# A shifted-window transformer block: image rows move whole, and the four engines take a new order

### What does this kernel compute?

```python
x = jnp.transpose(x, (0, 2, 3, 1))                     # B=16, H=W=56, C=192
shortcut = x
xs = jnp.roll(_ln(x, norm1_g, norm1_b), (-3, -3), axis=(1, 2))
xw = windows_of_7x7(xs)                                # (B*64, 49, 192)
q, k, v = split_heads(xw @ qkv_w.T + qkv_b)            # 6 heads of 32
attn = softmax(einsum('bhnd,bhmd->bhnm', q * SCALE, k) + rpb + mask)
out = einsum('bhnm,bmhd->bnhd', attn, v) @ proj_w.T + proj_b
x = shortcut + jnp.roll(image_of(out), (3, 3), axis=(1, 2))
h = gelu(_ln(x, norm2_g, norm2_b) @ fc1_w.T + fc1_b)
x = x + h @ fc2_w.T + fc2_b
return jnp.transpose(x, (0, 3, 1, 2))
```

### What was edited?

Each tile now moves as whole rows in one transfer (4 transfers per pair, 8 at the lower edge, where there were 8 and 16). The tiles of x and of the output therefore hold unshifted columns, and GpSimd's copy into windows and its last addition each become three instructions: seven windows, the left four columns of the last window, and its right three columns, which wrap round. Beside that the step lists of TensorE, ScalarE, VectorE and GpSimd are new, and so are most PSUM banks. The arithmetic is the same. The new lists of the other engines follow the same pattern as TensorE's and are left out, but for GpSimd's.

```diff
-PAIR_MOVES, EDGE_MOVES = 16 * 8, 16 * 16
+PAIR_MOVES, EDGE_MOVES = 16 * 4, 16 * 8
-CUT = W - SHIFT
+FULL, LAST = W - WS, W - (WS - SHIFT)
...
-        ORDER = [("pt", 2, 2, 2), ("f", 6, 1, 3), ("f", 7, 6, 3), ("qk", 1, 7, 1), ("o", 0, 1, 2),
-                 ("o", 1, 2, 2), ("pt", 3, 3, 2), ("qk", 2, 5, 1), ("f", 8, 6, 3), ("qk", 3, 7, 1),
-                 ("f", 9, 4, 3), ("v", 0, 3, 1), ("f", 10, 5, 3), ("pt", 4, 4, 2), ("pt", 5, 6, 2),
-                 ("f", 11, 5, 3), ("pt", 6, 7, 2), ("o", 2, 3, 2), ("o", 3, 4, 2), ("pt", 7, 6, 2),
-                 ("v", 1, 5, 1), ("xt", 0, 0, 0), ("pj", 0, 2, 2), ("xt", 1, 1, 0), ("xt", 2, 6, 0),
-                 ("r", 0, 7, 3), ("pj", 1, 3, 2), ("s", 0, 2, 1), ("s", 1, 4, 1), ("ql", 0, 7, 1),
-                 ("pj", 2, 2, 2), ("ql", 1, 4, 1), ("yt", 0, 0, 2), ("yt", 1, 5, 2), ("v", 2, 2, 1),
-                 ("yt", 2, 7, 2), ("yt", 3, 3, 2), ("r", 1, 1, 3), ("xt", 3, 4, 0), ("r", 2, 2, 3),
-                 ("ny", 0, 5, 2), ("s", 2, 0, 1), ("s", 3, 7, 1), ("ny", 1, 3, 2), ("ny", 2, 6, 2),
-                 ("v", 3, 2, 1), ("nt", 0, 5, 0), ("nt", 1, 4, 0), ("f", 0, 1, 2), ("f", 1, 7, 2),
-                 ("f", 2, 0, 2), ("s", 4, 5, 1), ("s", 5, 3, 1), ("f", 3, 6, 2), ("qk", 0, 2, 0),
-                 ("f", 4, 4, 2), ("pt", 0, 5, 1), ("nt", 2, 3, 0), ("pt", 1, 7, 1), ("f", 5, 6, 2)]
+        ORDER = [("f", 1, 2, 3), ("f", 2, 5, 3), ("f", 3, 0, 3), ("ny", 2, 3, 3), ("pt", 0, 7, 2),
+                 ("pt", 1, 6, 2), ("nt", 2, 2, 1), ("f", 4, 4, 3), ("qk", 0, 5, 1), ("pt", 2, 0, 2),
+                 ("pt", 3, 1, 2), ("o", 0, 6, 2), ("o", 1, 7, 2), ("qk", 1, 4, 1), ("f", 5, 3, 3),
+                 ("f", 6, 0, 3), ("f", 7, 2, 3), ("v", 0, 5, 1), ("qk", 2, 3, 1), ("f", 8, 1, 3),
+                 ("pt", 4, 0, 2), ("pt", 5, 2, 2), ("f", 9, 4, 3), ("pt", 6, 6, 2), ("xt", 0, 5, 0),
+                 ("o", 2, 0, 2), ("o", 3, 1, 2), ("pj", 0, 7, 2), ("f", 10, 2, 3), ("pt", 7, 6, 2),
+                 ("xt", 1, 7, 0), ("f", 11, 4, 3), ("r", 0, 2, 3), ("pj", 1, 4, 2), ("s", 0, 1, 1),
+                 ("s", 1, 0, 1), ("pj", 2, 5, 2), ("qk", 3, 2, 1), ("v", 1, 7, 1), ("yt", 0, 6, 2),
+                 ("yt", 1, 4, 2), ("ql", 0, 3, 1), ("ql", 1, 0, 1), ("yt", 2, 1, 2),
+                 ("yt", 3, 5, 2), ("xt", 2, 2, 0), ("r", 1, 7, 3), ("xt", 3, 0, 0), ("v", 2, 3, 1),
+                 ("s", 2, 7, 1), ("s", 3, 6, 1), ("r", 2, 4, 3), ("ny", 0, 2, 2), ("ny", 1, 5, 2),
+                 ("v", 3, 6, 1), ("nt", 0, 1, 0), ("nt", 1, 4, 0), ("s", 4, 0, 1), ("s", 5, 3, 1),
+                 ("f", 0, 7, 2)]
...
-                            image = tensor[b + par, c0:c1, row * W:(row + rows) * W].rearrange(
-                                "c (r w) -> c r w", w=W)
-                            yield image[:, :, SHIFT:W], tile[:, r, 0:CUT]
-                            yield image[:, :, 0:SHIFT], tile[:, r, CUT:W]
+                            yield (tensor[b + par, c0:c1, row * W:(row + rows) * W],
+                                   tile[:, r, :].rearrange("c r w -> c (r w)"))
...
+            def pieces(wins, rows):
+                wins = wins[:, :].rearrange("p (w r c) -> p w r c", w=NW, c=WS)
+                yield (wins[:, 0:NW - 1], rows[:, :, SHIFT:SHIFT + FULL]
+                       .rearrange("p r (w c) -> p w r c", c=WS))
+                yield (wins[:, NW - 1:NW, :, 0:WS - SHIFT], rows[:, :, LAST:W].unsqueeze(1))
+                yield (wins[:, NW - 1:NW, :, WS - SHIFT:WS], rows[:, :, 0:SHIFT].unsqueeze(1))
...
             def to_windows(t, i, slot):
...
-                pool.tensor_copy(xw[:, :].rearrange("p (w r c) -> p w r c", w=NW, c=WS),
-                                 xs[:, :, :].rearrange("p r (w c) -> p w r c", c=WS)
-                                 ).then_inc(xw_ready, 1)
+                for wins, cols in pieces(xw, xs):
+                    last = pool.tensor_copy(wins, cols)
+                last.then_inc(xw_ready, 1)
...
             def finish(m, i, slot):
...
-                pool.tensor_tensor(dst[:, :, :].rearrange("p r (w c) -> p w r c", c=WS),
-                                   x1[:, :].rearrange("p (w r c) -> p w r c", w=NW, c=WS),
-                                   b_fc2_sb[:, part:part + 1].unsqueeze(2).unsqueeze(3)
-                                   .to_broadcast([128, NW, WS, WS]), ALU.add).then_inc(out_ready, 1)
+                for wins, cols in pieces(x1, dst):
+                    last = pool.tensor_tensor(cols, wins, b_fc2_sb[:, part:part + 1].unsqueeze(2)
+                                              .unsqueeze(3).to_broadcast(list(wins.shape)), ALU.add)
+                last.then_inc(out_ready, 1)
```

More of the change, by code:

```diff
@@ L590, in iteration @@
                 u, m, r = t - 1, t - 2, t - 3
+                if has(r):
+                    hidden(r, 1)
+                    hidden(r, 2)
+                    hidden(r, 3)
+                    to_channels_2(r, 2)
+                if has(m):
+                    turn_probs(m, 0)
+                    turn_probs(m, 1)
+                if has(u):
+                    to_channels_1(u, 2)
+                if has(r):
+                    hidden(r, 4)
+                if has(u):
+                    queries_keys(u, 0)
                 if has(m):
                     turn_probs(m, 2)
+                    turn_probs(m, 3)
+                    attend(m, 0)
+                    attend(m, 1)
+                if has(u):
+                    queries_keys(u, 1)
                 if has(r):
+                    hidden(r, 5)
                     hidden(r, 6)
                     hidden(r, 7)
+                if has(m):
+                    attend(m, 2)
+                    attend(m, 3)
                 if has(u):
[L597 to L603, removed]
+                    values(u, 0)
                     queries_keys(u, 2)
@@ L606, in iteration @@
                     hidden(r, 8)
-                if has(u):
-                    queries_keys(u, 3)
+                if has(m):
+                    turn_probs(m, 4)
+                    turn_probs(m, 5)
                 if has(r):
                     hidden(r, 9)
-                if has(u):
-                    values(u, 0)
+                if has(m):
+                    turn_probs(m, 6)
+                if has(t):
+                    to_tokens_1(t, 0, slot)
+                if has(m):
+                    attend(m, 4)
+                    project_a(m, 0)
                 if has(r):
@@ L615, in iteration @@
                 if has(m):
-                    attend(m, 3)
-                    turn_probs(m, 4)
-                    turn_probs(m, 5)
+                    turn_probs(m, 7)
+                if has(t):
+                    to_tokens_1(t, 1, slot)
                 if has(r):
@@ L648, in iteration @@
                 if has(u):
-                    queries_keys_45(u, 1)
+                    queries_keys(u, 3)
+                    values(u, 1)
                 if has(m):
@@ L653, in iteration @@
                 if has(u):
-                    values(u, 2)
+                    queries_keys_45(u, 0)
+                    queries_keys_45(u, 1)
                 if has(m):
@@ L657, in iteration @@
                     to_tokens_2(m, 3, slot)
+                if has(t):
+                    to_tokens_1(t, 2, slot)
                 if has(r):
@@ L661, in iteration @@
                     to_tokens_1(t, 3, slot)
+                if has(u):
+                    values(u, 2)
+                    scores(u, 2)
+                    scores(u, 3)
                 if has(r):
@@ L684, in iteration @@
                 if has(m):
[L685 to L697, removed]
+                    hidden(m, 0)
             for t in range(0, PAIRS + 3):
@@ L825, in iteration @@
                 u, m, r = t - 1, t - 2, t - 3
[L826 to L834, removed]
+                if has(m):
+                    values_hi(m, 3)
+                    exponent(m, 3)
                 if has(u):
                     normed_hi_1(u, 0)
-                    normed_hi_1(u, 1)
                 if has(m):
-                    values_hi(m, 3)
-                    exponent(m, 2)
-                    exponent(m, 3)
+                    load_table(m, 1)
                 if has(r):
@@ L844, in iteration @@
                     activate(r, 1)
+                if has(u):
+                    normed_hi_1(u, 1)
+                if has(r):
                     activate(r, 2)
-                    activate(r, 3)
-                if has(u):
-                    queries_keys_hi(u, 0)
                 if has(m):
@@ L851, in iteration @@
                 if has(r):
-                    activate(r, 4)
-                    activate(r, 5)
+                    normed_hi_2(r, 2)
                 if has(m):
                     probs_hi(m, 1)
+                if has(r):
+                    activate(r, 3)
+                    activate(r, 4)
                 if has(u):
+                    queries_keys_hi(u, 0)
                     normed_hi_1(u, 2)
```

(211 more changed lines are left out.)

50 lines of the change are left out of this document (removed).

### Where does the old version spend its time?

The page is one execution under the profiler, slowest core; times in us unless marked ns, Lnnn a source line. Parts: engine busy times, 40 slices in busy tenths (PEclk is TensorE's granted clock), DMA queues, the critical chain, the costliest instruction groups (busy, mean ns, idle before and its releaser), DMA issues.

```text
span 3225.1 us, 139592 instructions
## 1 busy us (share of the span) xinstructions
PE 2961.1 (92%) x56368; PEld 2056.0 (64%) x56368; DVE 2716.9 (84%) x7078; ACT 2207.5 (68%) x4478; POOL 1880.4 (58%) x2764
## 2 busy tenths in 40 slices
PE   4899999999999999999999999999999999999997
PEld 3666666666666666666666666666666666666664
DVE  5788888888888888888888888888888888888885
ACT  2676676676676776776766766766766767667763
POOL 3465665565565565565655655655655656566554
PEclk8899999999999999999999999999999999999998
DMA  3043342342331442342432333423324423322101
GB/s 62 10 33 25 25 33 24 27 32 20 31 33 18 33 33 18 33 29 22 33 27 24 33 24 26 33 22 29 33 20 30 30 21 33 27 24 33 25 11 24
DMA packets 711397, 88.55 MB, mean 27 GB/s; under 512 B 709488, under 2 KB 710320, under 8 KB 710768
## 3 DMA queue, kind: packets, MB, share of 16 engines
q1 hardware_dynamic: 708016, 78.95, 30.0%
q10 hardware_dynamic: 2752, 0.67, 0.1%
HBM read 41.01 MB, written 38.54 MB: 25 GB/s over the span
## 4 chain that ended last, share of the span: by engine, by line
PE 42%; DVE 33%; issue 12%; ACT 7%; POOL 4%; another core or an unknown queue 1%; ACTq 1%; DVEq 0%; DMA 0%; POOLq 0%
PE ps L355 22%; PE ps L572 6%; DVE h_lo L1117 5%; DVE h_hi L1112 4%; DVE stats L986 4%; DVE row_max L1088 3%; PE ps L404 3%; PE ps L473 3%; DVE logits L1081 2%; PE ps L527 2%; PE ps L504 2%; DVE v_lo L1073 2%; POOL rstd L1288 2%; ACT x L797 2%; PE ps L419 2%
## 5 line engine op out<-in xcount | busy, mean ns | idle before, releaser
L1351 POOL TENSOR_TENSOR logits<-logits,row_max 128x392 f32<-128x392 f32 x384 | 354.3, 936 | 319.7 <-DVE row_max L1088 300.8
L808 ACT ACTIVATE gelu<-ps,bias 128x392 f32<-128x392 f32 x768 | 430.2, 590 | 116.4 <-PE ps L355 112.3
L1359 POOL TENSOR_TENSOR probs<-expd,row_inv 128x392 f32<-128x392 f32 x384 | 332.4, 866 | 302.3 <-DVE row_inv L1098 289.7
L730 ACT ACTIVATE xn_tok<-ps,shift,rstd 98x192 f32<-98x192 f32 x512 | 234.1, 511 | 340.0 <-POOL shift L1291 338.4
L1345 POOL TENSOR_TENSOR h_lo<-gelu,h_hi 128x392 f16<-128x392 f32 x384 | 385.3, 1009 | 51.0 <-DVE h_hi L1112 48.3
L1284 POOL TENSOR_TENSOR var<-mv,eps_sb 98x4 f32<-98x4 f32 x256 | 51.7, 202 | 607.1 <-DVE mv L994 603.0
L1112 DVE CAST h_hi<-gelu 128x392 f16<-128x392 f32 x768 | 340.0, 456 | 3.8 <-ACT gelu L808 3.6
L986 DVE BATCH_NORM_STATS2 stats<-ps 98x6 f32<-98x192 f32 x1024 | 305.9, 353 | 7.6 <-PE ps L405 2.3
L1117 DVE TENSOR_TENSOR h_lo<-gelu,h_hi 128x392 f16<-128x392 f32 x384 | 310.3, 821 | 0.1
L1288 POOL TENSOR_TENSOR rstd<-var,power_sb 98x4 f32<-98x4 f32 x256 | 258.8, 1011 | 20.0
L1081 DVE SCALAR_TENSOR_TENSOR logits<-ps,score_bias 128x392 f32<-128x392 f32 x384 | 209.7, 561 | 67.3 <-PE ps L473 35.8
(11 more groups left out here) (168 smaller groups left out, 9949.9 us busy)
## 6 DMA issues: line engine op xcount, KB each, us to landing
xa<-in_x SPq DMA_DIRECT2D x112, 185.5 KB
out_dram<-out_a SPq DMA_DIRECT2D x112, 185.5 KB
xb<-in_x SPq DMA_DIRECT2D x112, 92.8 KB
out_dram<-out_b SPq DMA_DIRECT2D x112, 92.8 KB
xa<-in_x SPq DMA_DIRECT2D x112, 10.5 KB
xb<-in_x SPq DMA_DIRECT2D x112, 5.2 KB
out_dram<-out_a SPq DMA_DIRECT2D x112, 10.5 KB
out_dram<-out_b SPq DMA_DIRECT2D x112, 5.2 KB
```

Of the source, the lines that this page charges most:

```text
L808: act.activation(gelu[:, j, :], bank("f", i)[:, 0:T], ACT.Gelu, bias=bias[:, BF1 + j:BF1 + j + 1], scale=1.0 / W_SCALE).then_inc(gelu_done, 1)
L1351: pool.tensor_tensor(rows, rows, row_max[:, n, :].unsqueeze(2) .to_broadcast([128, NW, N]), ALU.subtract).then_inc(s_shifted, 1)
L1359: pool.tensor_tensor(probs[:, par, p].rearrange("p g b n -> p (g b) n")[:, :, 0:N], expd[:, n % PH, :].rearrange("p (w n) -> p w n", n=N), ...
```

### How fast was the old version?

| | before |
|---|---|
| median of 3 runs | 3201.57 us (3196.55 to 3202.66) |
| the profiled execution, its own time | 3226.94 us |
| its span | 3225.1 us |
| VectorE busy | 2716.9 us, 84% |
| ScalarE busy | 2207.5 us, 68% |
| GpSimd busy | 1880.4 us, 58% |
| granted TensorE clock, mean | 0.983 |
| packets of the queue that moves x and the output | 708016, 78.95 MB, 30.0% of 16 DMA engines |
| share of the chain that ended last | PE 42%, DVE 33%, issue 12%, ACT 7%, POOL 4% |

### Faster or slower?

The kernel now needs 3.5% less time.

The changed kernel took 3089.15 us (median of 4 runs, 3082.98 to 3094.31) against 3200.72 us before: a ratio of 0.9652, with a 95% interval of 0.9632 to 0.9673, or 111.6 us less. The range and the direction of the prediction held; its likeliest time was 51 us too long.

What follows compares the result with a forecast made beforehand. The prediction took TensorE to bound the kernel, busy for 2961.1 of 3225.1 us. From 3202 us it took off 62 us of TensorE's waits, counting nothing for transfers, issue stalls or GpSimd: 3140 us, range 3040 to 3240.

Steps and rivals of the forecast that it cites:

- New orders take away waits of TensorE; about 62 us: TensorE's new step list and banks: about 60% of 105 us of waits won, 62 us, since new waits will arise.
- the three that had been named: TensorE's waits in the steady millisecond: k_lo 19.2 us, x_b 8.9 and x2a_hi 4.7, together 32.8 us or 3.3%.
- Those waits were the loss: TensorE's waits for k_lo, x_b and x2a_hi counted as time to win: 105 us if all three went.
- The transfers matter little, since GpSimd's copies hardly wait for them; the fall in issue stalls counts nothing: Transfers: GpSimd's copies waited only 6.4 us in all; 16.4 us of issue stalls may shrink, counted as nothing.
- TensorE bounds the kernel, so at most 264 us, its idle time, can be won: Whole kernel: TensorE busy 2961.1 of 3225.1 us, so at most about 264 us to win, part in the ramps.
- GpSimd's extra 1.9 us per pair are off the path: GpSimd's split copies and additions: about 1.9 us more per pair, 122 us in all, none on the path; GpSimd idles 42%.
- The other side: VectorE, with 5.7 us free in a pair, late once per pair: VectorE late for TensorE each iteration: a 1.7 us wait adds 109 us, giving about 3250 us; slower had chance 0.31.

### Why was the prediction right in direction and too cautious in size?

The change made the kernel 111.6 us faster (3200.72 to 3089.15 us) for two causes, each measured by itself: moving whole rows, put into the old kernel alone, won 45 us (3203.35 to 3158.15), and the new orders and banks alone 60 us (to 3142.98). The prediction had the second and put the first at nothing; that is why it came out 50 us short.

*New orders take away waits of TensorE; about 62 us.* Right in size: 60 us alone, and 69 us on top of the whole rows. With whole rows in both, the waits do account for it: TensorE's waits for other engines fell from 1.83 to 0.48 us per pair (the three that had been named are gone, a new one for pt_lo_sb of 0.42 us came), its issue stalls, in which it waits for nothing that the profile shows, rose by 0.28, and so its idle time fell from 2.70 to 1.67 us while its busy time stayed at 45.1. With the old transfers in both, the size was met partly by luck: of the 1.51 us per pair between the two traces 0.91 was busy time, and idle time fell by only 0.60, for TensorE's issue stalls grew from 61.3 to 94.7 us in 2600 us.

*Those waits were the loss.* Not shown by itself, and for the largest refuted: with the fourth query-key step put in another PSUM bank, the 49.3 us of waits for k_lo vanished and the time stayed (ratio 0.9986, 0.9968 to 1.0003), for 40.3 us of waits for pt_lo_sb arose. The old order, with whole rows, also nearly kept its pace when VectorE was relieved of 2.35 us and TensorE of 2.0 us per pair, both at once: 3145.93 against 3158.15 us (12 us won, or 43 if the difference between the chips is taken out by ratio), where 278 us of work were gone. The chain of waits in that trace passes through all four fixed lists; that the k_lo wait was only where TensorE stood fits this, and is not shown. What won the 60 us is the new lists as a whole; which step of them does it was not isolated.

*The transfers matter little, since GpSimd's copies hardly wait for them; the fall in issue stalls counts nothing.* This is the step that failed, 45 us. The transfers were not late. But their 708016 packets, mostly under 512 bytes, took 30.0% of the DMA engines' time against 8.9% for 65968, and with them went stalls of engines that waited for no data. (The transfers became half as many in the same edit; packets and transfers were not told apart.) With the old orders, whole rows took TensorE's issue stalls from 61.3 to 35.6 us in 2600 us and VectorE's 29.2 us of outside stalls to nothing; which of them carried the 45 us was not isolated. With the new orders, where VectorE had no such stalls, whole rows took TensorE's issue stalls from 94.7 to 51.9 us, 0.80 us per pair, or some 51 of the 54 us that they were worth there. So the term put at nothing is nearly all of it with the new orders. The narrow packets do not make all such stalls: with whole rows TensorE still paused for 2.0 to 2.6 us, mostly 239 us apart, at a DMA share of 0.03 or less, and after six of nine such pauses the granted clock fell.

That the stalled engines were short of instructions is an inference, and the pauses with idle DMA engines do not speak for it: the two instruction queues moved 8.93 MB for 139592 instructions, 64 bytes each. The Trainium skill ("Runtime: NRT & Kernel Launch", Instruction fetch mechanics) says that engines stream their instructions in blocks of 16 KiB through a DMA queue; the trace agrees with the size, 7.55 MB in 461 packets. It calls the cost mostly hidden; no run here shows whether it was. The Trainium skill ("DMA: Bandwidth & Descriptors", Specifications) wants transfers of at least 512 bytes for full rate; the trace agrees in direction, 30.0% of the DMA engines' time for the same 79 MB against 8.9%.

*TensorE bounds the kernel, so at most 264 us, its idle time, can be won.* Too narrow a bound: 48 us of busy time went as well. Matmuls at the lower clock count as busy, but that is only part of it: over the steady loop the granted clock was 0.991 on average before and 1.000 after, which by our estimate is 0.43 of the 0.87 us of busy time that a pair lost; the rest stays open. Nor does TensorE's work alone set the pace: with one of five matmuls of the first MLP product left out, its busy time fell by 1.6 us per pair, its idle time rose by as much, and the kernel took 3163 us with the old orders and whole rows (3158 without that) and 3089 us with the new (3089).

*GpSimd's extra 1.9 us per pair are off the path.* The size was right, 118 us or 1.84 us per pair (copies 106.3 to 166.4 us, additions 158.7 to 216.4). The row moves won 45 us with that cost in them; the cost alone was not tried.

*The other side: VectorE, with 5.7 us free in a pair, late once per pair.* It did not happen: VectorE is busy for 90% and TensorE's waits for other engines fell from 88.7 to 26.9 us in 2600 us. The 5.7 us is not what the rows give, which is 7.9 us (50.4 less 42.5). What paces the new order stays open: a relief of VectorE or of TensorE alone, by 2.35 and 2.0 us per pair, left it at 3088 and 3089 us.

### What carries over to other kernels?

Price a transfer by its packets as well as by who waits for its data: here the same bytes in eleven times the packets cost 45 to 54 us, in stalls of engines that waited for nothing visible, and a stalled TensorE also paid in clock. When two changes add up in time, look whether they also add up in what they save; here they did not. In a kernel of fixed lists on several engines the largest wait in the profile is not the sum to subtract; ask what ends next, and test with one changed bank before reworking a list. When a bank is moved, look at every later user of it.

### What did the runs show of the hardware that was not expected?

- A pause of 3.07 us in TensorE was followed by a granted clock of 0.50 to 0.52 (1.2 GHz) for about 6 us, though the engine worked all through that time; it was 1.00 again by 1510 us. With whole rows a pause of 1.99 us, with the DMA engines at a share of 0.03 or less, was followed by 0.64 and 0.51.
- Such pauses of TensorE came once in five pairs, some 245 us apart before (2.2 to 3.6 us) and mostly 239 us apart with whole rows in the old orders (2.0 to 2.6 us). No run tells what makes them.
- A wait of 2.9 us in every pair, made by exchanging two banks, cost 3.2 us per pair in the steady loop and took the mean clock from 0.983 to 0.956.
- VectorE's cast of the hidden layer (h_hi, 128x392) took 452 ns on average before, 479 with whole rows alone, 485 with the new orders alone and 551 after, while GpSimd's busy share rose from 58% to 64%. One changed bank in the old kernel gave 490 by itself, so the smaller differences say little. No run tells what it is; h_lo on the same engine went the other way, from 826 to 744 ns.
